# Mix stage of a recurrent audio block: narrow products on the two halves of the PE rows, and an interpolated input replaced by two products with scaled weights

**Trace summary.** How to read it: one execution, slowest core, us unless ns; L and a number is a source line. 1 busy time by engine, 2 the same in 40 slices (tenths; PEclk the granted TensorE clock), 3 DMA queues, 4 the chain that set the end, 5 groups by cost and what they waited for, 6 DMA issues and landing times. The chain is left out here.

```text
span 1301.8 us, 17052 instructions
## 1 busy us (share of the span) xinstructions
PE 1046.3 (80%) x4544; PEld 745.5 (57%) x4544; DVE 911.0 (70%) x1932; ACT 397.3 (31%) x817; POOL 608.6 (47%) x709
## 2 busy tenths in 40 slices
PE   7999995799995677777777716704999999999994
PEld 6888884466653222222222215503888888888883
DVE  2667667588887699999999959686545554554531
ACT  2333331287876000000000013302443444443431
POOL 0000000045456799999999847326742323233321
PEclk9999997799997899999999956755999999999998
DMA  3232222011111732033330051203533423433113
GB/s 113 74 89 83 86 81 91 9 41 65 57 71 51 116 48 35 14 49 48 48 48 8 0 194 58 73 1 109 195 88 91 126 65 88 129 90 65 26 25 77
DMA packets 108389, 91.90 MB, mean 71 GB/s; under 512 B 55396, under 2 KB 100072, under 8 KB 108200
## 3 DMA queue, kind: packets, MB, share of 16 engines
q1 hardware_dynamic: 91944, 78.54, 21.4%
q0 software_dynamic: 7680, 10.49, 4.9%
q10 hardware_dynamic: 8704, 2.10, 1.0%
HBM read 68.83 MB, written 24.38 MB: 72 GB/s over the span
## 5 line engine op out<-in xcount | busy, mean ns | idle before, releaser
L1757 PE MATMUL ps_ffn<-ffn_w,ffn_xT 128*128 x960 | 234.9, 394 | 3.1 <-DVE ffn_xT L1850 3.1
L1757 PEld LDWEIGHTS ps_ffn<-ffn_w,ffn_xT 128*128 128x128 f32 x960 | 176.1, 189 | 40.8 <-issue 3.8
L999 PE MATMUL ps_scan<-scan_outer,ident 128*128 128x512 f32 x256 | 137.3, 618 | 76.2 <-DVE scan_outer L1011 76.2
L1029 DVE TENSOR_TENSOR scan_prod<-ps_scan,scan_vec 128x1024 f32<-128x1024 f32 x128 | 155.4, 1214 | 2.3 <-PE ps_scan L999 2.0
L1856 DVE TENSOR_TENSOR ffn_hid_f<-ps_ffn,ffn_silu 128x512 f32<-128x512 f32 x80 | 55.2, 690 | 127.3 <-PE ps_ffn L1757 74.4
L999 PEld LDWEIGHTS ps_scan<-scan_outer,ident 128*128 128x128 f32 x256 | 43.4, 189 | 159.4 <-DVE scan_outer L1011 143.4
L996 PE MATMUL ps_scan<-scan_kv,ident 128*128 128x512 f32 x256 | 131.1, 594 | 0.7 <-POOL scan_kv L953 0.7
L953 POOL TENSOR_TENSOR scan_kv<-scan_vec 128x1024 f32<-128x1024 f32 x64 | 128.8, 2013 | 1.2 <-DMA scan_vec<-scan_rows 0.9
L1777 PE MATMUL ps_ffn<-ffn_w,ffn_hid 128*128 x320 | 122.8, 417 | 1.3 <-DVE ffn_y_out L1866 1.0
L1706 POOL TENSOR_TENSOR ffn_words<-ident 128x1 f32<-128x1 f32 x40 | 9.7, 242 | 229.6 <-DVE ffn_y_out L1866 218.5
L1368 ACT ACTIVATE out_sq<-out_yc 128x512 f32<-128x512 f32 x8 | 5.0, 630 | 365.9 <-DVE out_yc L1413 365.9
(11 more groups left out here) (365 smaller groups left out, 2176.8 us busy)
## 6 DMA issues: line engine op xcount, KB each, us to landing
raw<-in_w SPq DMA_DIRECT2D x27, 1024.0 KB, 5.1
scan_vec<-scan_rows SPq DMA_DIRECT2D x28, 320.0 KB, 7.3
tok_xT_in<-in_xT SPq DMA_DIRECT2D x32, 256.0 KB, 2.8
tok_x_in<-in_x SPq DMA_DIRECT2D x32, 256.0 KB, 2.8
scan_rows<-mix_scan SPq DMA_DIRECT2D x8, 768.0 KB, 3.7
scan_rows<-mix_v_raw SPq DMA_DIRECT2D x8, 256.0 KB, 2.1
scan_rows<-mix_scan SPq DMA_DIRECT2D x8, 256.0 KB, 2.2
y_rows<-scan_y ACTq DMA_DIRECT2D x32, 64.0 KB, 5.0
```

What stands on the lines that cost most here:

```text
L999: pe.matmul(ps[:, h, :], c.ident[:], outer[:, h, :], start=False, stop=True, skip_group_check=True).then_inc(added[h], 1)
L1029: dve.tensor_tensor(prod[:, tau % 4, h].rearrange("p m (i e) -> p m i e", e=GC), state, vecs, ALU.mult).then_inc(prod_ready[h], 1)
L1757: last = pe.matmul(ps_up[:, s % 2, m, :], xT[:, t % 2, a, k, :], w13[:, bass.ds(slots[t], 1), m, b, k, h * HN:(h + 1) * HN].rearrange("p o ...
```

**Timings so far.**

| what | value |
|---|---|
| time, median of 3 runs | 1303.78 us (1303.45 to 1309.83) |
| the profiled execution | 1303.54 us, span 1301.8 us |
| PE, DVE busy over the span | 1046.3 us (80%), 911.0 us (70%) |
| mix stage, 245 to 405 us: busy share | PE 96%, DVE 81%, ACT 77%, POOL 48% |
| L592 in that stage, 32 records | mean 427 ns |
| L592 and the next product, L628, in one slice | start at 328.46 and 329.32 us |
| granted clock, 225 to 245 us, then 245 to 265 us | 0.52, 1.00 |

**Task.**

```python
xx = shift(x) - x                        # the row before, 0 ahead of a sequence
mix = x + xx * time_maa_x
lo = tanh(mix @ maa_w1.T)                # 128 values, 4 groups of 32
lo = einsum('btgk,gkc->gbtc', lo, maa_w2)
xrg, xwa, xk, xv = x + xx * (lo + time_maa)
r = xrg @ Wr.T;  g = tanh(xrg @ gate_w1.T) @ gate_w2
k = xk @ Wk.T;   v = xv @ Wv.T
w2 = tanh(xwa @ decay_w1.T) @ decay_w2
w = -softplus(-(time_decay + w2)) - 0.5
kk = k + tanh(xk @ kkk_w1.T) @ kkk_w2    # normalised per head behind this
a = sigmoid(time_aaaaa + xwa @ aaa_w1.T @ aaa_w2)
ma = sigmoid(time_misc_a + xwa @ ma_w1.T @ ma_w2)
mk = sigmoid(time_misc_k + xk @ mk_w1.T @ mk_w2)
k = (k * ma + k * a * (1 - ma)) * exp(w * mk)
b = -kk * a
```

**Change tried.** The input `mix` is no longer computed. By linearity `mix @ W` is `x @ W + xx @ (time_maa_x * W)`: the scaled weights are formed once on VectorE, and `low1` accumulates four products in place of two. The products of the `hid_a` and `hid_b` rows are regrouped: those that need only rows 0 to 63 and those that need only rows 64 to 127 are issued as 64-row products, `zk` (decay and `mk`) and `am` (`a` and `ma`) get new PSUM banks, and the first half of `zk`, which needs both, is two products that accumulate, the second behind a semaphore on the first. All of them stand behind the wait for `z_read`, the `kkk` product too. The shift waits for the products that read `xx` instead of for those that read `mix`.

```diff
-        mix = sb("mix", [P, KC, SL])
+        maa_w1x = sb("maa_w1x", [P, KC, P])
...
-        za_sig = sb("za_sig", [P, 2, ST, 2, E])
-        mam_k = sb("mam_k", [P, 2, ST, 2, E])
+        zk_sig = sb("zk_sig", [P, 2, ST, 2, E])
+        am_sig = sb("am_sig", [P, 2, ST, 2, E])
...
             def low1(s):
-                pe.wait_ge(mix_ready, s + 1)
                 wait(pe, hb_act, s)
                 for k in range(KC):
-                    last = pe.matmul(ps_lo1[:, 0, :], maa_w1[:, k, :], mix[:, k, :], start=(k == 0), stop=(k == KC - 1))
+                    pe.matmul(ps_lo1[:, 0, :], maa_w1[:, k, :], c.xnT[:, k, s * SL:(s + 1) * SL], start=(k == 0), stop=False)
+                pe.wait_ge(xx_ready, s + 1)
+                for k in range(KC):
+                    last = pe.matmul(ps_lo1[:, 0, :], maa_w1x[:, k, :], xx[:, k, :], start=False, stop=(k == KC - 1))
                 last.then_inc(lo1_done, 1)
...
                 if t == 0:
                     pe.wait_ge(hb_act, s + 1)
-                if t == 0:
                     wait(pe, kk_ready, s)
+                    wait(pe, cum_read, s)
+                wait(pe, z_read, j)
+                pe.matmul(ps_zk[:, E:2 * E], hid_b[0:64, tok], w_b2[0:64, E:2 * E], start=True, stop=True)
+                pe.matmul(ps_am, hid_a[64:128, tok], w_a2[64:128, E:3 * E], start=True, stop=True)
+                pe.matmul(ps_zk[:, 0:E], hid_a[0:64, tok], w_a2[0:64, 0:E], start=True, stop=False).then_inc(zd_done, 1)
                 pe.matmul(ps_kkk[:, t * E:(t + 1) * E], hid_b[0:64, tok], w_b2[0:64, 0:E], start=True, stop=True).then_inc(kkk_done, 1)
-                wait(pe, z_read, j)
-                if t == 0:
-                    wait(pe, cum_read, s)
-                pe.matmul(ps_za[:, :], hid_a[:, tok], w_a2[:, 0:2 * E], start=True, stop=True)
-                pe.matmul(ps_mm[:, 0:E], hid_a[:, tok], w_a2[:, 2 * E:3 * E], start=True, stop=True)
-                pe.matmul(ps_mm[:, E:2 * E], hid_b[0:64, tok], w_b2[0:64, E:2 * E], start=True, stop=True).then_inc(z_done, 1)
+                pe.wait_ge(zd_done, j + 1)
+                pe.matmul(ps_zk[:, 0:E], hid_a[64:128, tok], w_a2[64:128, 0:E], start=False, stop=True).then_inc(z_done, 1)
...
             def shift(s):
...
+                wait(dve, lo1_done, s)
                 for k in range(KC):
                     dve.tensor_tensor(xxb[:, k, :, 1:T], xb[:, k, :, 0:T - 1], xb[:, k, :, 1:T], ALU.subtract)
                 for k in range(KC):
-                    chain(dve.tensor_scalar(xxb[:, k, :, 0:1], xb[:, k, :, 0:1], -1.0, None, ALU.mult))
-                wait(dve, lo1_done, s)
-                for k in range(KC):
-                    last = dve.scalar_tensor_tensor(out=mix[:, k, :], in0=xx[:, k, :], scalar=maa[:, k, 4:5],
-                                                    in1=x[:, k, :], op0=ALU.mult, op1=ALU.add)
-                last.then_inc(mix_ready, 1)
+                    last = dve.tensor_scalar(xxb[:, k, :, 0:1], xb[:, k, :, 0:1], -1.0, None, ALU.mult)
+                last.then_inc(xx_ready, 1)
...
             dve.wait_ge(w_in, 16 * len(MIX_WEIGHTS))
+            for k in range(KC):
+                dve.tensor_scalar(maa_w1x[:, k, :], maa_w1[:, k, :], maa[:, k, 4:5], None, ALU.mult).then_inc(w1x_ready, 1)
             shift(0)
```

More of the change, by code:

```diff
@@ L479, in mix_stage @@
         ps = ctx.enter_context(nc.psum_tensor("ps_mix", [P, 8, BANK], F32))
-        ps_rg, ps_kv, ps_kkk, ps_za, ps_mm = (ps[:, b, :] for b in range(5))
+        ps_rg, ps_kv, ps_kkk, ps_zk, ps_am = (ps[:, b, :] for b in range(5))
         pc = [ps[:, b, :].rearrange("p (c n) -> p c n", c=KC) for b in (5, 6, 7)]
@@ L486, in mix_stage @@
         w_in = c.mix_w_in
-        mix_ready, lo1_done, lo1_act, lo2_done, xm_ready = (sem(n) for n in ("mix_ready", "lo1_done", "lo1_act", "lo2_done", "xm_ready"))
+        xx_ready, w1x_ready, lo1_done, lo1_act, lo2_done, xm_ready = (sem(n) for n in ("xx_ready", "w1x_ready", "lo1_done", "lo1_act", "lo2_done", "xm_ready"))
         hag_done, hag_act, hb_done, hb_act = (sem(n) for n in ("hag_done", "hag_act", "hb_done", "hb_act"))
-        rg_done, kv_done, kkk_done, z_done = (sem(n) for n in ("rg_done", "kv_done", "kkk_done", "z_done"))
+        rg_done, kv_done, kkk_done, zd_done, z_done = (sem(n) for n in ("rg_done", "kv_done", "kkk_done", "zd_done", "z_done"))
         rg_read, kv_read, z_read, kk_ready = (sem(n) for n in ("rg_read", "kv_read", "z_read", "kk_ready"))
@@ L584, in cumulate @@
                     for t in range(ST):
-                        last = pe.matmul(ps_cum[w][:, t, :], tri[:, w, :], za_sig[:, par, t, 0, :], start=True, stop=True)
+                        last = pe.matmul(ps_cum[w][:, t, :], tri[:, w, :], zk_sig[:, par, t, 0, :], start=True, stop=True)
                 last.then_inc(cum_done, 1)
             def low1(s):
-                pe.wait_ge(mix_ready, s + 1)
                 wait(pe, hb_act, s)
                 for k in range(KC):
-                    last = pe.matmul(ps_lo1[:, 0, :], maa_w1[:, k, :], mix[:, k, :], start=(k == 0), stop=(k == KC - 1))
+                    pe.matmul(ps_lo1[:, 0, :], maa_w1[:, k, :], c.xnT[:, k, s * SL:(s + 1) * SL], start=(k == 0), stop=False)
+                pe.wait_ge(xx_ready, s + 1)
+                for k in range(KC):
+                    last = pe.matmul(ps_lo1[:, 0, :], maa_w1x[:, k, :], xx[:, k, :], start=False, stop=(k == KC - 1))
                 last.then_inc(lo1_done, 1)
@@ L639, in tile @@
                     pe.wait_ge(hb_act, s + 1)
-                if t == 0:
                     wait(pe, kk_ready, s)
-                pe.matmul(ps_kkk[:, t * E:(t + 1) * E], hid_b[0:64, tok], w_b2[0:64, 0:E], start=True, stop=True).then_inc(kkk_done, 1)
-                wait(pe, z_read, j)
-                if t == 0:
-                    wait(pe, cum_read, s)
-                pe.matmul(ps_za[:, :], hid_a[:, tok], w_a2[:, 0:2 * E], start=True, stop=True)
-                pe.matmul(ps_mm[:, 0:E], hid_a[:, tok], w_a2[:, 2 * E:3 * E], start=True, stop=True)
-                pe.matmul(ps_mm[:, E:2 * E], hid_b[0:64, tok], w_b2[0:64, E:2 * E], start=True, stop=True).then_inc(z_done, 1)
+                    wait(pe, cum_read, s)
[3 more added lines that the diff above has]
+                pe.matmul(ps_zk[:, 0:E], hid_a[0:64, tok], w_a2[0:64, 0:E], start=True, stop=False).then_inc(zd_done, 1)
+                pe.matmul(ps_kkk[:, t * E:(t + 1) * E], hid_b[0:64, tok], w_b2[0:64, 0:E], start=True, stop=True).then_inc(kkk_done, 1)
+                pe.wait_ge(zd_done, j + 1)
+                pe.matmul(ps_zk[:, 0:E], hid_a[64:128, tok], w_a2[64:128, 0:E], start=False, stop=True).then_inc(z_done, 1)
             pe.wait_ge(w_in, 16 * len(MIX_WEIGHTS))
             pe.wait_ge(tri_set, 5)
+            pe.wait_ge(w1x_ready, KC)
             low1(0)
@@ L699, in tiles @@
                     act.wait_ge(z_done, j + 1)
[L700 to L703, removed]
+                    act.activation(az[:, par, t, :], ps_zk[:, 0:E], ACT.Abs, bias=0.0)
+                    act.activation(neg[:, par, t, :], ps_zk[:, 0:E], ACT.Relu, scale=-1.0, bias=0.0)
+                    act.activation(zk_sig[:, par, t].rearrange("p m e -> p (m e)"), ps_zk, ACT.Sigmoid, bias=0.0)
+                    act.activation(am_sig[:, par, t].rearrange("p m e -> p (m e)"), ps_am, ACT.Sigmoid, bias=0.0).then_inc(z_read, 1)
             def sig_az(s, par):
@@ L776, in mixes @@
                 for g in which:
+                    dve.wait_ge(xx_ready, s + 1)
                     dve.wait_ge(lo2_done, 4 * s + g + 1)
@@ L800, in rates @@
                 chain(dve.scalar_tensor_tensor(out=ls[:], in0=ls[:], scalar=-0.5, in1=neg[:, par], op0=ALU.add, op1=ALU.subtract))
-                dve.tensor_tensor(wm[:], ls[:], mam_k[:, par, :, 1, :], ALU.mult).then_inc(wm_ready, 1)
+                dve.tensor_tensor(wm[:], ls[:], zk_sig[:, par, :, 1, :], ALU.mult).then_inc(wm_ready, 1)
                 dve.tensor_tensor(t0[:], q_raw[:, par],
@@ L805, in keys @@
             def keys(s, par):
-                a, ma = za_sig[:, par, :, 1, :], mam_k[:, par, :, 0, :]
+                a, ma = am_sig[:, par, :, 0, :], am_sig[:, par, :, 1, :]
                 chain(dve.scalar_tensor_tensor(out=t1[:], in0=ma, scalar=1.0, in1=a, op0=ALU.subtract, op1=ALU.mult))
```

**Forecast.** VectorE and the root chain were taken to set the pace from the second slice on. Fill neutral, five slices about 4.4 us, end 0.5 us: about 5 us less, 1298.8 us forecast, between 1296 and 1302.

**Effect.** New time over old: 0.9955, so close to no change.

The kernel takes 1297.45 us (median of 20 runs, 1295.63 to 1303.37) where the kernel before took 1304.1 us in the same runs: a ratio of 0.9955, 95% interval 0.9944 to 0.9966, about 5.9 us less (4.4 to 7.3 by the interval). The forecast was 1298.8 us.

The account below looks back on a forecast made before the run.

Parts of the forecast that it names:

- The main cause: Mix stage, middle slices: VectorE and the roots set the pace; removing its pair saves 0.88 us a slice, about 4.4 us.
- The fill: Start of the mix stage: neutral, two weight scalings and two products come in, the mix pair and its wait go out.
- the first slice: First of six slices shifting inside the loop: VectorE waits 1.2 us for ScalarE's logarithm, so the cut is absorbed there.
- The halves: TensorE's narrow products in each tile: products on disjoint rows overlap, an estimated 0.5 us less a tile from 2.74 us.
- the feared slower ending: Fill and first slices: no overlap, exposed wait, TensorE 1.5 us a slice longer sets the pace; 1307 us, no separate chance.
- The end: End of the last slice: it hangs on the last narrow product and gives 0.5 us.
- the largest term: Middle slices of the mix stage: five times 0.88 us taken off VectorE, about 4.4 us.

**Why the prediction was right, and where it was not.**

**The main cause, forecast: VectorE's own work sets the pace of the middle slices.** A slice of 256 tokens came round every 21.53 us before. The prediction read that VectorE waited in a middle slice for GpSimd's roots alone, and took the removed pair of operations, the one that computed the interpolated input, as the gain. The period fell to 20.54 us, and the 2.13 us in which VectorE waits for the roots stayed as they were (2.14 after). From the first multiplication with the roots to the sixth it went from 107.77 to 102.82 us, 4.95 us of the 6.12 us by which the stage shrank (193.24 to 187.12 us). With the narrow products alone, which give TensorE 0.91 us a tile, these five slices took 107.75 us. With the whole change and a dead pair of the same size back on VectorE the period was 21.32 us. With the whole change and two more products a slice on TensorE it was 20.55 us. With the scaled weights alone it came down to 20.55 us as well, TensorE's work grown.

TensorE's busy share of 96% said nothing about the pace. Where it had no idle time and the full clock it took 19.57 us for a slice before and 18.62 us after. The rest of the share was a late start being made up, with no idle time in the slice between the first two multiplications with the roots, and work at the lower clock: the granted clock stood at 0.50 from 323 to 326 us and from 388 to 391 us, and VectorE's period did not feel it.

**The size of that term was short.** The prediction took 0.88 us a slice, the length of the merged record of the pair, and the period fell by 1.00 us. From its start to the next start the pair took 0.80 us. Behind each of the two small operations ahead of it VectorE used to wait for that operation's end, and they took 0.40 us from the first start to the start of the pair; without the waits they take 0.14 us. That is 1.06 us, of which about 0.06 came back in the mixes. The prediction had not counted the waits. The Trainium skill, in "VectorE: DVE Perf Modes", section "The DRAIN you can't avoid", says of a series of copies that a semaphore after each costs nothing more than one at the end. The trace here, with operations of 128x4 values, does not agree: without the two waits the next operation started 0.26 us sooner.

**The fill was forecast as neutral, and the first slice as absorbing the cut; both failed.** The multiplication with the roots in the first slice came at 41.03 us of the stage instead of 42.41, 1.38 us earlier. The prediction said that VectorE's wait for ScalarE's logarithm there absorbs the cut. But behind that wait VectorE also waited 0.85 us for the roots, and this wait ended last. With the shorter sequence the roots are asked for earlier and that wait is gone. From the operation behind the logarithm to the multiplication it was 5.00 us (267.45 to 272.45) and is 4.20 (270.80 to 275.00): 0.80 us of the 1.38. With a dead pair of the same size back on VectorE the 0.85 us were back and the multiplication came at 42.06 us.

The other 0.58 us are TensorE's, as the logarithm comes that much earlier (36.83 us of the stage, not 37.41). The second slice's low-rank input starts 0.34 us later and takes 0.89 us longer with four products, and the narrow products of two tiles give back 1.82. While the stage fills VectorE does wait for TensorE. The prediction read two waits for a TensorE product in the whole stage, but its rows begin at 250 us. Another, of 4.83 us, ends at 236.97 us, and one of 1.05 us for the `kkk` product, in the last slice, was not counted.

TensorE's clock had a part in the fill that no run separates. Before, the granted clock stayed at 0.50 until about 14.3 us of the stage. After, it was at 1.00 from about 5.0 to 8.4 us, fell to 0.50 and rose again at about 15.2 us; the twelve 32-row records of the first slice took 1.16 us in place of 2.10.

**The halves overlap more than estimated.** I had 0.5 us a tile for the narrow products, issued on rows 0 to 63 and on rows 64 to 127, and the trace has 0.91 us (2.74 to 1.83). The first products on the two halves start together, within 0.01 us. This is as the Trainium skill has it ("TensorE: Matmul & The Clock Gate", section "Part 3: Packing small matmuls — row/col tiling"): products on distinct row groups run at the same time. The wait between the two accumulating products stayed small enough to fit in the 1.83 us. So the feared slower ending, TensorE 1.5 us a slice longer, did not come up. Had it come up, TensorE would have needed some 21.1 us a slice, an estimate from its 19.57 us before and those 1.5 us, and would have set the pace against VectorE's 20.54. With two more products a slice on top of the change TensorE needed 19.48 us and the period was 20.55 us, so that work cost nothing in the middle and 4.0 us in the first two slices.

**The end was forecast to gain 0.5 us and lost 0.2.** From the sixth root multiplication the stage took 43.06 us before and 43.27 us after. Before, the end did hang on the last narrow product, as the prediction had it: ScalarE waited 1.53 us for it, and VectorE 0.77 us for ScalarE's squares behind it. The step that failed is that shorter narrow products bring it forward. The last tile starts when ScalarE has copied the gate: in the trace after, TensorE stood idle 1.93 us for that copy (0.33 us before) and then ran at half clock, with 2.07 us for the four records that had taken 1.13. From the tile's start to its first narrow product went 4.75 us, not 3.22. The `kkk` product, now issued behind three others, kept VectorE waiting 2.04 us (1.05 before), and the chain behind that wait ended last. How much of the 0.2 us is the clock and how much the new order was not tried: with the narrow products alone, where these four records took 1.13 us, the end took 43.47 us.

**The sum.** Forecast: 0 in the fill, 4.4 in five slices, 0.5 at the end, about 5 us. Found: 1.38, 4.95 and -0.21 us, together 6.12 us. The gain missed in the fill, 1.38 us, and the loss at the end partly offset each other. That the time came within the range is the merit of the largest term; the other two were wrong. The ratio of 0.9955 is the outcome that had a chance of 0.70, less than 0.5% faster, though its interval reaches just past 0.5%.

**The two halves together give more than their sum.** Narrow products alone shortened the stage by 1.91 us, scaled weights alone by 2.35, both by 6.12. Alone, the scaled weights leave TensorE 20.44 us of work a slice, and it never makes up its late start: it had no idle time in five slices. The second slice took 22.21 us against 21.64 before, only part of which the trace shows as waits. With the shorter narrow products beside them it took 20.69. So the narrow products, worth nothing in a steady slice, protect the gain of the scaled weights while the pipeline fills.

**What to carry to other kernels.**

Do not take the busiest engine for the one that sets the pace. Find a slice in which the engine has no idle time and the full clock, and hold its time for the slice against the period: TensorE, 96% busy, took 19.57 of 21.53 us. Where several waits follow each other, the one that ends last decides whether a cut is absorbed. Count a removed operation from its start to the next start, with the waits on itself that go with it. Work added to an engine that is off the path in the steady slices can still be on it while the pipeline fills; two more products a slice, 0.86 us at the full clock, cost 4.0 us in the first two slices and nothing in the steady ones. Move work off the pacing engine together with something that relieves the engine that takes it over.

**What the runs showed of the hardware.**

- The two halves of the array gave more than I had counted on: 64-row products on them start within 0.01 us of each other (both at 332.51 us), and a tile's narrow work fell from 2.74 to 1.83 us.
- TensorE's granted clock fell in the last slice after a short idle time. Windows of the kernel after:

```profile
392.00:396.00 4.00, 2.13 (x12) 1.37 (x10) 3.33 (x5) 3.97 (x8) 3.42 (x8) 0.99 0.00 0
396.00:399.00 3.00, 2.77 (x7) 2.24 (x8) 1.46 (x1) 2.98 (x7) 2.33 (x6) 0.50 0.00 0
400.00:402.00 2.00, 2.00 (x12) 1.48 (x11) 0.53 (x1) 0.85 (x3) 1.99 (x2) 1.00 0.00 0
```

  The columns are busy time and instructions of TensorE, its weight loads, VectorE, ScalarE and GpSimd, then the granted clock, the DMA share and GB/s. It stood at 0.50, the 1.2 GHz level, behind 1.93 us without products, and was back at 1.00, 2.4 GHz, by 400 us. In the run with the narrow products alone TensorE waited 1.18 us at the same place and its four records took 1.13 us, the full clock. With two more products a slice it waited 1.93 us and these four records took 1.13 us too, but four full-height records 3.3 us further on took 1.69 us where 1.03 is usual. So an idle stretch of one and the same length did not always have its effect at the same place.
- Less work for TensorE in an unchanged period went with more time at the lower clock, in one trace each. Between 290 and 395 us the granted clock fell to 0.50 twice before (323 to 326 and 388 to 391 us), five times with the narrow products alone, and not at all with the scaled weights alone, where TensorE had no idle time. One of the five, behind 1.57 us of idle time, in the same columns:

```profile
319.00:325.00 6.00, 6.00 (x14) 3.69 (x14) 5.72 (x14) 1.89 (x5) 2.19 (x2) 0.50 0.47 175
```

  VectorE's period in that run was 21.55 us in every one of the five slices, within 0.01 us.
